# Beginning the second expert stage before the last sequence is routed

## The diff under test

The list of tiles is made twice. Inside `attention_b`, once six sequences are counted, an early list holds the tiles that these six fill completely; at least 41 (`EARLY`) of those exist. `attention_b` ends after the moments of the last sequence. `experts` starts with the early list. Between its tiles stand the rest of the routing of the last sequence, the last two scatters of the one before it, and a second list in three groups (the full tiles of before, one more tile of each expert that has more, and the rest), which is in force from tile 41 on. Four of the inserted steps use the bank of PSUM into which the tiles are transposed. The loads of results of the first six sequences wait for 56 tiles (`OLD_DONE`), those of the last two for all 71. The first expert stage keeps its form.

```diff
+OLD = NB - 2
+EARLY = -(-(OLD * T * NK - NE * (P - 1)) // P)
+SENT_THERE = 6
+OLD_DONE = OLD * T * NK // P + NE
...
+def late_sizes(nc, dve, g, rt, rg):
+    per = lambda a: a.unsqueeze(2).to_broadcast([P, NE, CAP // P])
+    step = rt.late_step
+    dve.wait_ge(rg.lo_done, rg.lo["counts", NB - 1])
+    nc.vector.tensor_copy(rt.size[:, 0, :], rt.tiles[:]).then_inc(step, 1)
...
+def late_firsts(nc, dve, g, rt):
...
+def late_facts(nc, dve, g, rt):
...
-def experts(nc, g, name, pl, out=None):
+def experts(nc, g, name, pl, out=None, rt=None):
...
-        turn_bank = pb("turn_bank")
+        last_seq = NB - 1
+        rg = Ring(nc, ctx, f"{name}_ring", 1,
+                  [] if rt is None else [("rows", last_seq), ("scores", last_seq), ("counts", last_seq), ("table", 0)], split_by)
+        turn_bank = rg.bank[0]
+        APPLIED, DOUBLED, TURNED, SCORED, RANKED, COUNTED, SIZED, PLACED, TOLD, SENT = 5, 9, 11, 12, 13, 15, 17, 18, 20, 12
...
+        LOADED, ADDED = (1, 0, 3, 2, 5, 4, 7, 6), (1, 3, 5, 0, 2, 4, 7, 6)
...
         def _(sp):
-            sp.wait_ge(pl.table_done, 2)
-            for i in range(2):
-                sp.wait_ge(pl.scattered[i], NB // 2 * NK * QT * 16)
+            if rt is not None:
+                sp.wait_ge(pl.early_done, 1)
+                for i in range(2):
+                    sp.wait_ge(pl.scattered[i], OLD // 2 * NK * QT * 16)
             for i in range(NT):
-                row = sp.value_load(pl.table[0:1, 1, i:i + 1], min_val=0, max_val=NE * CAP - P)
+                if i == (0 if rt is None else EARLY):
+                    sp.wait_ge(pl.table_done, 2)
+                    for k in range(2):
+                        sp.wait_ge(pl.scattered[k], NB // 2 * NK * QT * 16)
+                row = sp.value_load(table_of(i)[0:1, 1, i:i + 1], min_val=0, max_val=NE * CAP - P)
...
-                for b in range(NB):
+                for at, b in enumerate(LOADED):
+                    tiles = {0: OLD_DONE, OLD: NT}.get(at)
+                    for i in range(NY if tiles else 0):
+                        sp.wait_ge(y_out[i], len(range(i, tiles, NY)) * 16)
...
             def turn(i):
                 pe.wait_ge(xs_in[i % NX], i // NX * 16 + 16)
+                if rt is not None and i == TURNED + 1:
+                    pe.wait_ge(rg.hi_done, rg.hi["rows", last_seq])
+                if rt is not None and i == SCORED + 1:
+                    pe.wait_ge(rg.lo_done, rg.lo["scores", last_seq])
+                if rt is not None and i == COUNTED + 1:
+                    pe.wait_ge(rg.lo_done, rg.lo["counts", last_seq])
+                if rt is not None and i == TOLD + 1:
+                    pe.wait_ge(pl.table_done, 2)
...
+                if rt is not None and s in (TURNED, SCORED, COUNTED, TOLD):
+                    pe.wait_ge(xs_lo_done, s + 1)
+                if rt is not None and s == TURNED:
+                    route_turn(nc, pe, g, rt, rg, last_seq)
...
         def _(dve):
...
+                if rt is not None and s == RANKED:
+                    route_rank(nc, dve, g, rt, rg, last_seq)
+                if rt is not None and s == COUNTED:
+                    route_place(nc, dve, g, rt, rg, last_seq)
+                if rt is not None and s == SIZED:
+                    late_sizes(nc, dve, g, rt, rg)
+                if rt is not None and s == PLACED:
+                    late_firsts(nc, dve, g, rt)
+                if rt is not None and s == PLACED + 1:
+                    late_facts(nc, dve, g, rt)
+                if rt is not None and s == TOLD:
+                    plan_table(nc, dve, g, rg, pl)
...
         def _(pool):
...
+                rstd(nc, pool, g, rt.m, last_seq)
+                for j in range(SENT_THERE, NK * QT):
+                    route_scatter(nc, pool, g, rt, last_seq - 1, j)
+                route_dest(nc, pool, g, rt, last_seq)
...
+                j = i - SENT
+                if rt is not None and j % 2 == 0 and 0 <= j // 2 < NK * QT:
+                    route_scatter(nc, pool, g, rt, last_seq, j // 2)
...
-def attention_b(nc, g, pl):
+def attention_b(nc, g, pl, rt):
...
+    PLANNED = OLD * NP + COUNTED + 1
+    TOLD = PLANNED + 1
-    steps = range(-2, NPAIR + NP)
+    steps = range(-2, NPAIR + MEANT + 1)
...
+                if n == PLANNED:
+                    plan_tiles(nc, dve, g, rt, rg, OLD, g.full_steps)
+                if n == TOLD:
+                    early_table(nc, dve, g, rg, pl)
...
-            plan_tiles(nc, dve, g, rt, rg)
-            plan_table(nc, dve, g, rg, pl)
```

More of the change, by code:

```diff
@@ L310 @@
 HI_ONLY = ("rows", "wg")
-LO_ONLY = ("scores", "counts", "table")
+LO_ONLY = ("scores", "counts", "early", "table")
 def split_by(key):
@@ L567, in __init__ @@
         self.spread_done = sem("spread_done")
+        self.size = sb("size", [P, 3, NE], F32)
+        self.start = sb("start", [P, 3, NE], F32)
+        self.total = sb("total", [P, 3], F32)
+        self.late_first = sb("late_first", [P, 3, NE], F32)
+        self.late_nth = sb("late_nth", [P, 3, NE], F32)
+        self.late_below = sb("late_below", [P, 3, NE], F32)
+        self.late_inside = sb("late_inside", [P, 3, NE], F32)
+        self.late_facts = sb("late_facts", [P, 3, 3, NE], F32)
+        self.late_own = sb("late_own", [P, 3, 3, NE], F32)
+        self.late_step = sem("late_step")
 def rows_free(eng, rt, b):
@@ L644, in route_rank @@
         nc.vector.memset(rt.taken[:, QT * NE:], 0.0).then_inc(rt.taken_done, 1)
-    else:
+    elif ("counts", b - 1) in rg.at:
         ring_filled(dve, rg, ("counts", b - 1))
@@ L708, in route_scatter, with plan_tiles @@
                                  in_=rows[:, j // QT, j % QT, :], in_offset=None).then_inc(rt.scattered[b % 2], 16)
-def plan_tiles(nc, dve, g, pl, rg):
+def plan_tiles(nc, dve, g, pl, rg, seen, steps):
     per = lambda a: a.unsqueeze(2).to_broadcast([P, NE, CAP // P])
-    dve.wait_ge(rg.lo_done, rg.lo["counts", NB - 1])
-    nc.vector.tensor_tensor(pl.count[:], pl.base[:, NB, :], g.expert_row[:], ALU.subtract).then_inc(pl.step, 1)
+    dve.wait_ge(rg.lo_done, rg.lo["counts", seen - 1])
+    nc.vector.tensor_tensor(pl.count[:], pl.base[:, seen, :], g.expert_row[:], ALU.subtract).then_inc(pl.step, 1)
     nc.vector.tensor_copy(pl.facts[:, 0, :], g.expert_id[:]).then_inc(pl.step, 1)
     dve.wait_ge(pl.step, 2)
-    nc.vector.tensor_tensor(pl.over, per(pl.count[:]), g.steps[:].unsqueeze(1).to_broadcast([P, NE, CAP // P]),
+    nc.vector.tensor_tensor(pl.over, per(pl.count[:]), steps[:].unsqueeze(1).to_broadcast([P, NE, CAP // P]),
                             ALU.is_gt).then_inc(pl.step, 1)
@@ L764, in plan_table, with early_tell, early_table @@
     nc.vector.tensor_scalar(pl.valid[:], bank[:, 2 * P:3 * P], g.index[:, 0:1], None, ALU.is_gt).then_inc(pl.table_done, 1)
+def early_tell(nc, pe, g, rt, rg):
+    key = ("early", 0)
+    pe.wait_ge(rt.spread_done, 1)
+    ring_free(pe, rg, key)
+    nc.tensor.matmul(rg.of(key)[:, 0:3 * P], g.ones[:], rt.spread[:].rearrange("p k i -> p (k i)"), start=True,
+                     stop=True).then_inc(rg.filled, 1)
+def early_table(nc, dve, g, rg, pl):
+    key = ("early", 0)
+    bank = rg.of(key)
+    ring_filled(dve, rg, key)
+    nc.vector.tensor_copy(pl.early_table[:],
+                          bank[:, 0:2 * P].rearrange("p (k i) -> p k i", k=2)[:, :, 0:EARLY]).then_inc(pl.early_done, 1)
+    nc.vector.tensor_scalar(pl.early_valid[:], bank[:, 2 * P:2 * P + EARLY], g.index[:, 0:1], None,
+                            ALU.is_gt).then_inc(rg.lo_done, 1)
@@ new lines, in late_sizes @@
+def late_sizes(nc, dve, g, rt, rg):
[3 more added lines that the diff above has]
+    nc.vector.tensor_copy(rt.size[:, 0, :], rt.tiles[:]).then_inc(step, 1)
+    nc.vector.tensor_copy(rt.start[:, 1, :], rt.tiles[:]).then_inc(step, 1)
+    nc.vector.memset(rt.start[:, 0, :], 0.0).then_inc(step, 1)
+    nc.vector.tensor_tensor(rt.count[:], rt.base[:, NB, :], g.expert_row[:], ALU.subtract).then_inc(step, 1)
+    dve.wait_ge(step, 4)
+    nc.vector.tensor_tensor(rt.over, per(rt.count[:]), g.steps[:].unsqueeze(1).to_broadcast([P, NE, CAP // P]),
+                            ALU.is_gt).then_inc(step, 1)
+    dve.wait_ge(step, 5)
+    nc.vector.tensor_reduce(rt.tiles[:], rt.over, AX.X, ALU.add).then_inc(step, 1)
+    dve.wait_ge(step, 6)
+    nc.vector.tensor_tensor(rt.below[:], rt.tiles[:], rt.size[:, 0, :], ALU.subtract).then_inc(step, 1)
+    dve.wait_ge(step, 7)
+    nc.vector.tensor_scalar(rt.size[:, 1, :], rt.below[:], 1.0, None, ALU.min).then_inc(step, 1)
+    dve.wait_ge(step, 8)
+    nc.vector.tensor_tensor(rt.size[:, 2, :], rt.below[:], rt.size[:, 1, :], ALU.subtract).then_inc(step, 1)
+    nc.vector.tensor_tensor(rt.start[:, 2, :], rt.size[:, 0, :], rt.size[:, 1, :], ALU.add).then_inc(step, 1)
@@ new lines, in late_firsts @@
+def late_firsts(nc, dve, g, rt):
+    step = rt.late_step
+    before = rt.better[:, 0:3 * NE, :].rearrange("p (g e) j -> p g e j", g=3)
+    dve.wait_ge(step, 10)
```

(98 more changed lines are left out.)

97 lines of the change are left out of this document (57 added, 40 removed).

## The computation

```python
xt = x.reshape(B * S, D)                       # 4096 tokens, D = 128
scores = xt @ Wg.T                             # 8 experts
topk_scores, topk_idx = jax.lax.top_k(scores, TOP_K)    # 2 of 8
gate = jax.nn.silu(jnp.einsum('td,ehd->teh', xt, W1))   # H = 352
up = jnp.einsum('td,ehd->teh', xt, W2)
y = jnp.einsum('teh,edh->ted', gate * up, W3)
...
out = jnp.einsum('te,ted->td', w, y)           # w: the score of each chosen expert
...
x = x + _L0_ffn_ref(_layernorm(x, axis=-1), L0_ffn_Wg, L0_ffn_W1, L0_ffn_W2, L0_ffn_W3)
```

## Baseline

| what | us |
|---|---|
| median of 3 runs | 1345.52 (1344.63 to 1348.88) |
| the profiled execution, its own time | 1348.16 |
| its span in the trace | 1346.3 |
| PE busy in the span | 1175.4 (87%) |
| VectorE (DVE) busy | 911.4 (68%) |
| ScalarE (ACT) busy | 781.6 (58%) |
| GpSimd (POOL) busy | 684.1 (51%) |

### Its profile

The page is one execution under the profiler, slowest core; times in us unless marked ns, Lnnn a source line. Parts: engine busy times, 40 slices in busy tenths (PEclk is TensorE's granted clock), DMA queues, the critical chain, the costliest instruction groups (busy, mean ns, idle before and its releaser), DMA issues. The chain is left out here.

```text
span 1346.3 us, 27445 instructions
## 1 busy us (share of the span) xinstructions
PE 1175.4 (87%) x7985; PEld 953.2 (71%) x7985; DVE 911.4 (68%) x2483; ACT 781.6 (58%) x2186; POOL 684.1 (51%) x885
## 2 busy tenths in 40 slices
PE   4999459999389999999999999999999994599991
PEld 3778449999267777767767777777777762599991
DVE  4987738878266676777767767767676663487873
ACT  3556324454167777776776777777767762344440
POOL 2266724444244554665654755756646554244442
PEclk9989679999689999999999999999999996799996
DMA  8983112221087666676766766666666650222216
GB/s 273 378 130 67 38 50 62 58 62 49 24 177 157 147 151 139 150 158 127 154 150 137 155 150 145 153 138 149 146 130 154 134 118 22 50 61 61 61 49 190
DMA packets 122654, 165.12 MB, mean 123 GB/s; under 512 B 40164, under 2 KB 84079, under 8 KB 122512
## 3 DMA queue, kind: packets, MB, share of 16 engines
q1 hardware_dynamic: 109648, 144.34, 47.4%
q0 software_dynamic: 8640, 16.93, 4.2%
q10 hardware_dynamic: 4224, 2.10, 0.5%
HBM read 26.59 MB, written 36.96 MB: 47 GB/s over the span
## 5 line engine op out<-in xcount | busy, mean ns | idle before, releaser
L1526 POOL TENSOR_TENSOR b_probs<-b_probs,b_recip 128x128 f32<-128x128 f32 (+3 forms) x512 | 354.6, 722 | 258.6 <-DVE b_recip L1750 257.9
L484 ACT ACTIVATE b_probs<-b_s_bank,b_neg_max 128x256 f32<-128x256 f32 (+3 forms) x512 | 265.2, 528 | 43.4 <-DVE b_neg_max L476 39.7
L476 DVE TENSOR_REDUCE b_neg_max<-b_s_bank 128x1 f32<-128x256 f32 (+3 forms) x512 | 219.6, 480 | 44.9 <-PE b_s_bank L468 44.7
L1382 POOL DMA_INDIRECT y_rows<-f_y_sb,f_dest x142 | 139.5, 982 | 190.9 <-DVE f_y_sb L1355 184.1
L1583 PE MATMUL b_s_bank<-b_stack 128*128 128x256 f32 (+3 forms) x1024 | 193.6, 331 | 6.8 <-DMA b_stack<-b_qk 4.3
L423 PE MATMUL b_ring<-ident,b_probs 128*128 128x128 f32 x1280 | 173.9, 274 | 5.2 <-ACT b_v L352 2.6
L423 PEld LDWEIGHTS b_ring<-ident,b_probs 128*128 128x128 f32 x1280 | 144.7, 141 | 29.7 <-issue 6.2
L352 ACT ACTIVATE b_pt<-b_ring 128x512 f32<-128x512 f32 (+1 forms) x192 | 94.1, 525 | 123.1 <-PE b_ring L423 123.1
L1583 PEld LDWEIGHTS b_s_bank<-b_stack 128*128 128x128 f32 x1024 | 146.5, 190 | 24.9 <-issue 12.7
L1325 ACT ACTIVATE f_hid_hi<-f_hid_bank 128x384 fp32r<-128x384 f32 x142 | 69.8, 491 | 157.2 <-PE f_hid_bank L1278 157.2
L493 PE MATMUL b_pv_bank<-b_pt,b_v 128*64 128x512 f32 (+3 forms) x1024 | 152.0, 439 | 1.3 <-ACT b_pt L352 1.3
(11 more groups left out here) (301 smaller groups left out, 2631.5 us busy)
## 6 DMA issues: line engine op xcount, KB each, us to landing
b_stack<-b_qk SPq DMA_DIRECT2D x128, 384.0 KB, 3.7
b_stack<-b_qk SPq DMA_DIRECT2D x128, 256.0 KB, 4.5
x_sorted<-a_blank SPq DMA_DIRECT2D x64, 260.0 KB, 5.3
b_stack<-b_qk SPq DMA_DIRECT2D x128, 128.0 KB, 3.8
f_xs<-x_sorted SPq DMA_DIRECT2D x142, 65.0 KB, 1.9
b_yc<-y_rows SPq DMA_DIRECT2D x16, 256.0 KB, 3.9
f_yc<-y_rows SPq DMA_DIRECT2D x16, 256.0 KB, 5.1
y_rows<-f_y_sb,f_dest POOLq DMA_INDIRECT x142
```

The costliest lines, as they stand in the source:

```text
L476: nc.vector.tensor_reduce(sc.neg_max[:, i:i + 1], s_tile(sc, i), AX.X, ALU.max, negate=True).then_inc(sc.max_done, 1)
L484: nc.scalar.activation(probs[:, P_AT[i]:P_AT[i] + (i + 1) * P], s_tile(sc, i), ACT.Exp, bias=sc.neg_max[:, i:i + 1], accum_out=sums[:, i:i ...
L1382: nc.gpsimd.indirect_dma_start(out=g.y_rows, out_offset=bass.IndirectOffsetOnAxis(dest[:, i:i + 1], 0), in_=y_sb[i % NY][:], in_offset=Non ...
L1526: nc.gpsimd.tensor_tensor(part, part, recip[:, i:i + 1].to_broadcast([P, (i + 1) * P]), ALU.mult).then_inc(probs_done, 1)
```

## A guess before measuring

TensorE was taken to set the pace in the expert stages, 2.17 us a tile, standing still at both ends of the second. Terms of -26, -13 and +18.5 us gave about -21: 1324 us, range 1313 to 1334.

## Measured

Change in run time: -0.71%.

| | before | after |
|---|---|---|
| median, us | 1345.08 (1343.59 to 1348.88, 4 runs) | 1336.64 (1336.16 to 1338.72, 4 runs) |
| ratio to before, 95% interval | | 0.9929 [0.9916, 0.9942] |
| span of the profiled execution, us | 1346.3 | 1334.4 |
| last moments of attention end | 1125.60 | 1130.41 |
| first tile of the second expert stage | 1157.95 | 1133.53 |

What follows compares the result with a forecast made beforehand.

Steps and rivals of the forecast that it cites:

- The gap ahead of the first tile: Before the second expert stage: the first tile needs only the end of attention, taken as 26 us off.
- Two bounds: First tile of the second expert stage: near 1133 counting the exit from VectorE's last work, near 1129 if early scatters have drained.
- The early plan in attention: Inside attention: working out the early list of tiles there costs about 3 us more.
- The work between tiles: Second expert stage: routing and plan that ran alone now stand between tiles, costing 9, 2.5 and 4 us.
- VectorE's arithmetic: Between tiles: VectorE's routing and plan, with only 20 us of 100 free, hold TensorE up for 9 us.
- TensorE's own part: Between tiles: TensorE's own share of the inserted work costs 2.5 us.
- four handovers of the bank: Between tiles: the four handovers of the one turn bank cost 4 us.
- The end: After the last tile: 4 loads of 16 left, issues some 4 us, last reduction to last sum about 10; 13 us off.
- The prediction's way to a slower time: Tiles 11 to 21: stalls bring the clock to 0.50, insertions cost double, about 1350 us; slower was given 0.02.

## Afterwards

### Why the prediction was wrong

**The main cause of what was measured.** The kernel is 8.4 us (0.7%) faster, because the loads of the first six sequences' results no longer stand behind the last tile: with these loads put back there, and the early start kept, it took 1346.58 us, against 1336.64 for the whole change and 1346.1 before. The early start by itself wins no more than it costs. In the traces it wins 29.2 us ahead of the first tile and loses 20.8 us between the tiles and 4.8 us in attention, and 2.7 us at the kernel's exit stay in the kernel that has the early start alone. The largest part of the loss between the tiles is one bank of PSUM that is handed to and fro: TensorE writes results of the routing into the bank into which it transposes the tiles, and the next tile's transpose waits until VectorE has read them. With scores, counts and the second table moved to free columns of another bank and read earlier in VectorE's step, and all the work kept but for a narrower table, the kernel took 1326.90 us, 9.7 us less.

**The range failed, the direction did not.** 1324 us was forecast, 1313 to 1334; 1336.64 was measured. The sum had four terms.

- *The gap ahead of the first tile, forecast at 26 us off.* 29.2 us went; the first tile begins 3.1 us behind the last moments. Two bounds were given, a first tile near 1133 if the block's exit of 5.5 us counts from VectorE's last work, and 3.4 us behind that work if it does not; the second held, and the value taken between them was too careful by 3 us. (The first tile did begin at 1133.53, but only because attention ended 4.8 us later.)
- *The early plan in attention, forecast at 3 us.* 4.8 us, or 5.6 between the first and the last head. VectorE's 5.6 us there were unbroken, and one product of 128x64 took 2.21 us instead of 0.22 beside four GpSimd products. In four pieces, 3.8 of the 5.6 came back in the trace. The 3 us had no row behind them; what they left out is that the heads wait for an unbroken stretch as a whole.
- *The work between tiles, forecast at 15.5 us.* This is the step that failed in its make-up, too: VectorE's arithmetic 9, TensorE's own part 2.5, four handovers of the bank 4. 20.8 us were measured. The four tile steps with a handover are 13.8 us over the normal pitch of 2.17 (4.87, 4.64, 5.01 and 7.97 us); in this are some 3 us of TensorE's own work (0.66, 0.95, 0.43 and 0.91) and, at the table, 1.9 of waiting for the last piece of the plan. The steps that hold VectorE's ranking and the plan's first two pieces are 3.4 us over. The two tiles behind the scores and the table are 3.0 over, at about half clock. So some 9 us are left for the handovers (13.8 less 3 less 1.9), not 4, and 3 more come behind them by the clock, while the arithmetic is 5.3 (3.4 and 1.9), not 9. Of the 9 us, 5.6 are TensorE's waits right ahead of the four transposes; the rest, smaller waits around them and a granted clock of 0.78 in the table's step, was not taken apart. Two runs bear out the split. With three of the four results in another bank, their steps were 5.8 us shorter in the trace and the tiles right behind them 3.5. Without the second plan's arithmetic, the ranking kept, the kernel took 1331.07 us, 5.6 less than the change, where the trace has 4.1 for that part (2.2 and 1.9). The error of thought: the handovers were put at 1 us each, with no row behind it. But the read stood last in VectorE's step, behind work that needs ScalarE, which needs TensorE's own last transposes; so at each handover TensorE ran out of work, for 1.1 to 1.8 us ahead of the transpose alone.
- *The end, forecast at 13 us off.* 8.3 us. To the last sum 11.0 went; after it 2.7 came back. Twelve of sixteen loads do leave the path, and the issues of the other four shrink to 2.0 us, under the 4 forecast. But the eight stores stay, and with them 2.1 MB that now run beside the 1 MB of last loads: the last of these had landed 6.6 us after the first was issued. With most stores issued sooner, by sums moved from GpSimd to VectorE, it was 7.8 us. At the exit the wait for TensorE's queue is 3.1 us and was 0.9. It is 3.6 us also where all loads wait for the last tile, so it belongs to the rest of the change, and the loads by themselves brought 11 of the 13; why the wait grew is open, as no run took it apart.

Put together: 3.2 us better than forecast ahead of the first tile, 1.8 worse in attention, 5.3 worse between the tiles and 4.7 worse at the end make 8.6, the difference between the forecast sum (-20.5) and that of the two profiled executions (-11.9). By the medians it is -8.4; the execution of before that was profiled took 1348.16 us, 3.1 over the median.

**The clock.** The prediction's way to a slower time had the granted clock at 0.50 from tile 11 to 21 and the insertions at double cost. Half of that mechanism happened. With TensorE busy 3.35 of 5.1 and then 2.08 of 3.4 us around the first two handovers, the granted clock fell, and in the next 3.7 us, in which TensorE was busy throughout, it was 0.58, near the lower of its two levels (1.2 of 2.4 GHz). But it came back within a tile or two each time. With the scores in the other bank TensorE was busy 3.20 of 3.20 us there and the clock stayed at 1.00. The Trainium skill, "TensorE: Matmul & The Clock Gate", section "HAM oscillation — how this bites in real kernels", describes waits for DMAs between bursts of matmuls that bring the array back to half rate again and again. The rows here show the same fall, to 0.58 and 0.54, behind waits for a bank.

**The bank.** That the next transpose waits for the scores to be copied out, though it needs 128 of 512 columns, is what the kernel's semaphores say. The Trainium skill, "PSUM — Partial Sum Buffer", section "PSUM bank collisions raise a hardware error", wants two engines' accesses kept apart by bank and 32-partition quadrant, whatever columns they touch. The tiles here fill all 128 partitions, so by that rule spare columns of the same bank would be no way out; no run here shows a collision. The run that moved the three results used a bank whose reader, the tile's own reduction, comes early in VectorE's step. It changed the bank and the place of the read together, so which of the two brought how much of the 9.7 us is not shown.

### What to carry to other kernels

Work that is moved from a gap into a saturated loop costs more there than its own time when it takes a buffer that the loop hands on every turn: price it by the way from the write to the last read in the loop's order, not by the length of the read. Look first for a second buffer with spare columns whose reader comes early in the step, and read the result out there. And when loads leave the path at the end, count the stores that stay as traffic beside what is left of the loads.

### What the runs showed of the hardware

The same tile step had very different lengths in different executions, and the granted clock differed with it. The step with the scores took 4.64 us in the first profile of the change and 7.20 us in the second. Windows of the second, that step and the tile behind it:

```profile
1162.20:1169.40 7.20, 5.89 (x24) 5.44 (x25) 2.17 (x8) 1.23 (x3) 1.48 (x2) 0.50 0.07 21
1169.40:1173.40 4.00, 3.98 (x16) 3.93 (x17) 1.33 (x4) 0.74 (x2) 0.25 (x1) 0.50 0.04 16
```

There the clock had fallen one step sooner, behind the transposed rows, and a whole tile at 0.50 takes 3.98 us of TensorE's time, against 2.17. Such steps may be a reason why times differ between executions, but that is not shown: the change's own times lie 2.6 us apart in four executions and 4.8 in five others, with the three results in another bank they lie within 0.6 us in four, and before the change, without any handover between tiles, 6.0 us apart in thirteen (1343.71 to 1349.67).

VectorE operations can be held by GpSimd operations beside them. An add of 128x512 took 4.49 us beside three GpSimd sums of 3.70 us in all, and 0.69 when those sums were made by VectorE. In attention a product of 128x64 took 2.21 us beside four GpSimd products of 2.87 us in all, 0.22 in the kernel before, where no GpSimd arithmetic ran beside it, and 0.19 with the early plan in four pieces, where it fell beside none either. That taking the hold away at the end did not shorten the kernel clear of noise (1337.43 us against 1338.17, timed side by side) shows that it was not what set the time there.
